# Feature-interaction tower: 2-field tiles with the maps held in PSUM

### Which function is being tuned?

```python
e = jnp.stack([tbl_0[ids[:, 0]], ..., tbl_38[ids[:, 38]]], axis=1)        # (1024, 39, 16)
...
    h = x
    for i, S in enumerate([128, 128, 128]):
        Fk = h.shape[1]                                                   # 39, 64, 64
        Wr = Ws[i].reshape(39, Fk, S)
        out = jax.nn.relu(jnp.einsum('bfd,bgd,fgs->bsd', x, h, Wr) + bs[i][None, :, None])
        if i != n_layers - 1:
            h, direct = (out[:, :S // 2], out[:, S // 2:])
        else:
            direct = out
        outs.append(direct)
    z = jnp.sum(jnp.concatenate(outs, axis=1), axis=-1)
...
h = jnp.concatenate([z, dense_ctx], axis=1)
h = jnp.maximum(h @ W_top1 + b_top1, 0.0)
h = jnp.maximum(h @ W_top2 + b_top2, 0.0)
y = h @ W_top3
```

### What was edited?

The kernel is written anew without loops on the engines. A tile of layers 1 and 2 now pairs 2 fields with all 64 maps: partitions 0 to 63 hold field i, 64 to 127 field 20+i. The maps are one operand for all 20 tiles of a layer; ScalarE writes them into both halves of a PSUM bank (hb), and VectorE reads them there. The field operand xa has 20 tiles, one buffer, and each op's rows for the next chunk are fetched in two 64-row transfers once layer 2 has used them. The order is layer 1 of chunk c, layer 0 of c+1, layer 2 of c. Split tiles are 3 + 6 + 6; their products go to PSUM (zd, one buffer), ScalarE rounds and VectorE subtracts from there. Product ops are of 3 or 2 tiles. The sums run per chunk and the MLP per 8 chunks, in pieces between the matmuls. The stores to x_rows move to SyncE.

```diff
-QI, QN = 5, 8
-RJ, RN = 4, 16
-SPLIT_OPS = ((1,), (0, 1), (0, 1))
-PLAIN_OPS = ((0,), (2, 3, 4), (2, 3, 4))
-PLAIN_RING, SPLIT_RING, ACC_RING = 4, 2, 4
+TILES = FP // 2
+D1, D2 = Op("dve", 0, 3), Op("dve", 3, 3)
+F1, F2, F3, F4, F5 = Op("plain", 6, 3), Op("plain", 9, 3), Op("plain", 12, 3), Op("plain", 15, 3), Op("plain", 18, 2)
+D0 = Op("dve", 0, 3)
+FA, FB = Op("plain", 3, 2), Op("plain", 5, 2)
+PRODUCTS = ((D0, FA, FB), (F1, D1, F2, F3, D2, F4, F5), (F1, D1, F2, F3, D2, F4, F5))
+MATMULS = ((FA, FB, D0), (F1, F2, D1, F3, F4, D2, F5), (F1, F2, D1, F3, F4, D2, F5))
+PLAIN_RING, SPLIT_RING, ACC_RING = 5, 4, 2
...
-        xa = sb("xa", [P, 2, QI, N])
-        hb = [sb(f"hb{n}", [P, RJ, N]) for n in (1, 2)]
+        xa = sb("xa", [P, TILES, N])
+        hb = [ps(f"hb{n}", [P, N]) for n in (1, 2)]
+        zd = ps("zd", [P, 3, N])
...
         @block.sync
+            def load_xa(c, op):
+                for q in range(2):
+                    sp.dma_start(xa[H * q:H * (q + 1), op.tile0:op.tile0 + op.tiles],
+                                 window(x_rows[c, TILES * q + op.tile0:TILES * q + op.tile0 + 1],
+                                        [[0, H], [1, op.tiles * N]])).then_inc(xa_loaded[op], 16)
...
+            for c in range(CHUNKS):
+                if c + 2 < CHUNKS:
+                    store_x(c + 2)
+                    for op in PRODUCTS[0]:
+                        product_done(0, c + 1, op)
+                    load_l0(c + 2, (0,))
+                if c + 1 < CHUNKS:
+                    for i, op in enumerate(PRODUCTS[2]):
+                        product_done(2, c, op)
+                        load_xa(c + 1, op)
+                        if c + 2 < CHUNKS and i in (3, 5):
+                            load_l0(c + 2, (1 if i == 3 else 2,))
...
         @block.vector
+                return (xa[:, op.tile0:op.tile0 + op.tiles, :],
+                        hb[layer - 1][:].unsqueeze(1).to_broadcast([P, op.tiles, N]))
+
+            def product(layer, c, op):
+                rows = rows_of(layer)
+                if layer > 0:
+                    dve.wait_ge(xa_loaded[op], 2 * 16 * (c + 1))
+                a, b = operands(layer, c, op)
+                if op.kind == "plain":
+                    n = PLAIN_NO[layer, c, op]
+                    if n >= PLAIN_RING:
+                        dve.wait_ge(used, USED_NO[PLAIN_OP[n - PLAIN_RING]] + 1)
+                    nc.vector.tensor_tensor(zp[0:rows, n % PLAIN_RING, 0:op.tiles], a, b, ALU.mult).then_inc(plain_ready, 1)
+                else:
+                    n = SPLIT_NO[layer, c, op]
+                    if n >= 1:
+                        dve.wait_ge(dve_low, n)
+                    nc.vector.tensor_tensor(zd[0:rows, 0:op.tiles], a, b, ALU.mult).then_inc(split_product, 1)
+
+            def low(layer, c, op):
+                rows, slot = rows_of(layer), SPLIT_NO[layer, c, op] % SPLIT_RING
+                dve.wait_ge(high_ready, SPLIT_NO[layer, c, op] + 1)
+                nc.vector.tensor_tensor(zl[0:rows, slot, 0:op.tiles], zd[0:rows, 0:op.tiles],
+                                        zh[0:rows, slot, 0:op.tiles].bitcast(F32), ALU.subtract).then_inc(dve_low, 1)
+
+            def layer0(c):
+                dve.wait_ge(l0_loaded, 16 * 2 * ROT * (c + 1))
+                product(0, c, D0)
+                product(0, c, FA)
+                product(0, c, FB)
+                low(0, c, D0)
+
+            def layer12(layer, c):
+                dve.wait_ge(hb_ready[layer - 1], c + 1)
+                product(layer, c, F1)
+                product(layer, c, D1)
+                product(layer, c, F2)
+                product(layer, c, F3)
+                low(layer, c, D1)
+                product(layer, c, D2)
+                product(layer, c, F4)
+                product(layer, c, F5)
+                low(layer, c, D2)
...
+            for c in range(CHUNKS):
+                layer12(1, c)
+                if c + 1 < CHUNKS:
+                    layer0(c + 1)
+                if c >= 1:
...
+                    sums(c - 1)
+                layer12(2, c)
...
         @block.scalar
+            def hidden(layer, c, src, rows):
...
+                relu(hb[layer][low_rows, :], src, rows, layer)
+                relu(hb[layer][high_rows, :], src, rows, layer).then_inc(hb_ready[layer], 1)
...
+            for c in range(CHUNKS):
+                if c >= 1:
+                    out2(c - 1)
+                high(1, c, D1)
+                if c + 2 < CHUNKS:
+                    copy_xt(c + 2)
...
+                high(1, c, D2)
...
+                if c + 1 < CHUNKS:
+                    high(0, c + 1, D0)
...
+                out1(c)
...
+                high(2, c, D1)
+                if c + 1 < CHUNKS:
+                    out0(c + 1)
+                high(2, c, D2)
```

More of the change, by code:

```diff
@@ L88, in count_before @@
[L88 to L102, removed]
@@ L105, in split_no, with __init__ @@
[L105 to L110, removed]
+BATCH_CHUNKS = 8
+NB = BATCH_CHUNKS * B
+BATCHES = CHUNKS // BATCH_CHUNKS
+STORES = 4
+class Op:
+    def __init__(self, kind, tile0, tiles):
+        self.kind, self.tile0, self.tiles = kind, tile0, tiles
+D1, D2 = Op("dve", 0, 3), Op("dve", 3, 3)
+F1, F2, F3, F4, F5 = Op("plain", 6, 3), Op("plain", 9, 3), Op("plain", 12, 3), Op("plain", 15, 3), Op("plain", 18, 2)
@@ new lines @@
+D0 = Op("dve", 0, 3)
+FA, FB = Op("plain", 3, 2), Op("plain", 5, 2)
+OPS = ((D0, FA, FB), (D1, D2, F1, F2, F3, F4, F5), (D1, D2, F1, F2, F3, F4, F5))
+L0_UV = {D0: (1, 1), FA: (0, 0), FB: (0, 2)}
+PRODUCTS = ((D0, FA, FB), (F1, D1, F2, F3, D2, F4, F5), (F1, D1, F2, F3, D2, F4, F5))
+MATMULS = ((FA, FB, D0), (F1, F2, D1, F3, F4, D2, F5), (F1, F2, D1, F3, F4, D2, F5))
+SPLITS = [sum(op.tiles for op in ops if op.kind != "plain") for ops in OPS]
+PLAINS = [sum(op.tiles for op in ops if op.kind == "plain") for ops in OPS]
@@ new lines, with numbered @@
+SPLIT_AT = (0, SPLITS[0], SPLITS[0] + SPLITS[1])
+LAYERS = [(0, 0)]
+for _c in range(CHUNKS):
+    LAYERS += [(1, _c)] + ([(0, _c + 1)] if _c + 1 < CHUNKS else []) + [(2, _c)]
+LAYER_NO = {layer: n for n, layer in enumerate(LAYERS)}
+def numbered(orders, kinds):
+    places = {}
+    for layer, c in LAYERS:
+        for op in orders[layer]:
+            if op.kind in kinds:
+                places[layer, c, op] = len(places)
+    return places
+PLAIN_NO = numbered(PRODUCTS, ("plain",))
+SPLIT_NO = numbered(PRODUCTS, ("dve",))
@@ L113, in build @@
+USED_NO = numbered(MATMULS, ("plain", "dve"))
+PLAIN_OP = {n: key for key, n in PLAIN_NO.items()}
+SPLIT_OP = {n: key for key, n in SPLIT_NO.items()}
+PLAIN_RING, SPLIT_RING, ACC_RING = 5, 4, 2
 def build(nc, io):
@@ L194, in build @@
-        split_used = sem("split_used")
+        dve_low = sem("dve_low")
+        used = sem("used")
         acc_copied = sem("acc_copied")
-        h_copied = sem("h_copied")
-        h_stored = [sem(f"h{n}_stored") for n in (1, 2)]
+        hb_ready = [sem(f"hb{n}_ready") for n in (1, 2)]
         r01_summed = sem("r01_summed")
         r2_summed = sem("r2_summed")
[L200 to L203, removed]
@@ L245, in hb_of, with rows_of @@
[L245 to L255, removed]
+        def rows_of(layer):
+            return ROWS0 if layer == 0 else P
+        raw = [flat(zp[0:ROWS0, 3])[:, 0:SPLITS[0] * S], zp[:, 1:3].rearrange("p r t n -> p (r t n)")[:, 0:SPLITS[1] * S],
+               wt12[:, 0:SPLITS[2] * S]]
@@ L286, in used @@
[L286 to L310, removed]
-                    load_hb(2, n2)
@@ new lines, in store_x, with load_l0 @@
+            def store_x(c):
+                sp.wait_ge(xt_copied, c + 1)
+                for start, half, es in ((0, 0, E), (0, 1, E), (FP, 0, 3), (FP, 1, 2)):
+                    row = start + half * GATHERS // 2
+                    sp.dma_start(window(x_rows[c, row:row + 1], [[B, HALF], [GATHERS * N, es], [1, B]]),
+                                 xt[:, c % 2, half, 0:es]).then_inc(x_stored[c % 2], 16)
+            def load_l0(c, some=range(ROT)):
+                if 0 in some:
+                    sp.wait_ge(x_stored[c % 2], STORES * 16 * (c // 2 + 1))
+                for r in some:
+                    sp.dma_start(lx[FP * r:FP * (r + 1)],
+                                 window(x_rows[c], [[N, FP], [FAR * N, 2], [1, N]])).then_inc(l0_loaded, 16)
+                    sp.dma_start(ly[FP * r:FP * (r + 1)],
+                                 window(x_rows[c, r:r + 1], [[N, FP], [ROT * N, 4], [1, N]])).then_inc(l0_loaded, 16)
@@ L330, in _ @@
-            step(edge_step(0), edge_step(1))
+            for n in (1, 2):
+                sp.dma_start(raw[n], flat(io[f"w{n}"][:, 0:SPLITS[n]])).then_inc(w_loaded[n], 16)
+                sp.dma_start(wp[n][:], io[f"w{n}"][:, SPLITS[n]:]).then_inc(wp_loaded[n], 16)
+            store_x(0)
+            load_l0(0)
+            for op in PRODUCTS[1]:
+                load_xa(0, op)
+            store_x(1)
+            for op in PRODUCTS[0]:
```

(205 more changed lines are left out.)

518 lines of the change are left out of this document (99 added, 419 removed).

### What does the profiler show before the change?

The page is one execution under the profiler, slowest core; times in us unless marked ns, Lnnn a source line. Parts: engine busy times, 40 slices in busy tenths (PEclk is TensorE's granted clock), DMA queues, the critical chain, the costliest instruction groups (busy, mean ns, idle before and its releaser), DMA issues.

```text
span 1397.1 us, 12753 instructions
## 1 busy us (share of the span) xinstructions
PE 1279.7 (92%) x4032; PEld 730.8 (52%) x4032; DVE 1231.7 (88%) x582; ACT 425.8 (30%) x412; POOL 547.8 (39%) x341
## 2 busy tenths in 40 slices
PE   0589999999999999999999999999999999899997
PEld 0245555555555555565555555556545555456555
DVE  0588899898999989899998989989898998989994
ACT  0232333233223323333332322333322332333221
POOL 7628810487007840088303880058600783000000
PEclk9899999999999999999999999999999999999998
DMA  5758765557765555676655676555677655567410
GB/s 124 168 145 178 155 126 106 126 116 146 149 144 115 110 136 116 144 155 117 124 118 123 135 155 142 104 124 115 138 144 150 117 107 136 111 144 152 105 34 1
DMA packets 110342, 176.56 MB, mean 126 GB/s; under 512 B 48126, under 2 KB 53478, under 8 KB 102135
## 3 DMA queue, kind: packets, MB, share of 16 engines
q1 hardware_dynamic: 59269, 160.92, 53.8%
q10 hardware_dynamic: 40594, 12.67, 4.4%
q0 software_dynamic: 10464, 2.79, 2.4%
HBM read 163.66 MB, written 12.65 MB: 126 GB/s over the span
## 4 chain that ended last, share of the span: by engine, by line
DVE 55%; issue 18%; DMA 16%; PE 7%; POOL 1%; DVEq 1%; ACT 1%; SPq 0%; ACTq 0%; POOLq 0%
DVE zl L424 21%; DVE zp L409 19%; DVE zs L418 15%; DMA xa<-x_rows 14%; PE acc L538 5%; POOL xg L354 1%; DMA xg<-in_table,index 1%; DMA hb<-x_rows 1%; PE h_ps L559 1%; DVE sum L430 1%; DMA hb<-h_rows 0%; ACT zh L627 0%; PE h_ps L551 0%; PE h_ps L549 0%; SPq L276 0%
## 5 line engine op out<-in xcount | busy, mean ns | idle before, releaser
L538 PE MATMUL acc<-zp,wp 128*128 128x512 f32 (+1 forms) x1792 | 806.1, 597 | 22.2 <-DVE zp L409 22.2
L354 POOL DMA_INDIRECT xg<-in_table,index x320 | 533.8, 1668 | 599.5 <-issue 517.6
L538 PEld LDWEIGHTS acc<-zp,wp 128*128 128x128 f32 (+1 forms) x1792 | 337.4, 191 | 391.1 <-issue 352.7
L627 ACT CAST zh<-zs 128x2048 fp32r<-128x2048 f32 (+1 forms) x160 | 290.6, 1817 | 761.4 <-DVE zs L418 721.8
L538 PE MATMUL acc<-zh,ws 128*128 128x512 f32 (+1 forms) x1216 | 449.7, 430 | 48.0 <-DVE zl L424 47.7
L409 DVE TENSOR_TENSOR zp<-xa,hb 128x2048 f32<-128x2048 f32 x189 | 431.5, 2283 | 0.0
L418 DVE TENSOR_TENSOR zs<-xa,hb 128x2048 f32<-128x2048 f32 x126 | 288.1, 2286 | 92.0 <-DMA xa<-x_rows 87.8
L424 DVE TENSOR_TENSOR zl<-zs,zh 128x2048 fp32r<-128x2048 f32 (+1 forms) x160 | 348.5, 2178 | 3.2 <-ACT zh L627 3.1
L538 PEld LDWEIGHTS acc<-zh,ws 128*128 128x128 f32 (+1 forms) x1216 | 229.0, 188 | 162.1 <-DVE zl L424 95.6
L538 PE MATMUL acc<-zl,ws 128*128 128x512 f32 (+1 forms) x608 | 238.5, 392 | 0.0
L538 PEld LDWEIGHTS acc<-zl,ws 128*128 128x128 f32 (+1 forms) x608 | 114.7, 189 | 41.8 <-issue 23.2
(11 more groups left out here) (29 smaller groups left out, 121.2 us busy)
## 6 DMA issues: line engine op xcount, KB each, us to landing
hb<-h_rows SPq DMA_DIRECT2D x63, 1024.0 KB
xa<-x_rows SPq DMA_DIRECT2D x160, 256.0 KB, 9.6
ly<-x_rows SPq DMA_DIRECT2D x93, 320.0 KB
lx<-x_rows SPq DMA_DIRECT2D x93, 160.0 KB
h_rows<-hst ACTq DMA_DIRECT2D x64, 128.0 KB, 2.3
xg<-in_table,index POOLq DMA_INDIRECT x320, 6.8
x_rows<-xt ACTq DMA_DIRECT2D x64, 40.0 KB, 1.6
wp<-in_w SPq DMA_DIRECT2D x2, 768.0 KB, 12.0
```

The lines of the kernel that those rows point to most:

```text
L354: nc.gpsimd.indirect_dma_start(xg[:, k, m, :], None, io["table"], bass.IndirectOffsetOnAxis(index[:, k, m:m + 1].bitcast(U32), 0)).then_in ...
L538: last = nc.tensor.matmul(out, w, z, start=(first and n == 0), stop=(final and n == len(passes) - 1))
L627: nc.scalar.copy(zh[0:rows, slot, 0:tiles], zs[0:rows, slot, 0:tiles]).then_inc(high_ready, 1)
```

### What were the times without the change?

| | before |
|---|---|
| time, median of 3 runs | 1396.96 us (1394.45 to 1398.36) |
| span of the profiled execution | 1397.1 us |
| TensorE busy (matmul) | 1279.7 us, 92% |
| TensorE weight loads | 730.8 us, 52% |
| VectorE busy | 1231.7 us, 88% |
| ScalarE busy | 425.8 us, 30% |
| GpSimd busy | 547.8 us, 39% |
| moved by DMA | 176.56 MB, mean 126 GB/s |

### What happened to the run time?

Change in run time: +12.5%.

The change takes the kernel from 1397.60 to 1571.99 us (1571.18 to 1576.21); the ratio is 1.1252, with a 95% interval of 1.1222 to 1.1282. The forecast was 1373 us, faster.

The account below looks back on a forecast made before the run. Field loads through the single xa buffer were taken as the limit: 105 us of start and end plus 31 periods of 40.9 us make 1373 us, 8 in 10 between 1305 and 1450.

Parts of the forecast that it names:

- where the limit lies: Loop through single xa: rows fetched after layer 2, wanted straight after in layer 1; field loads become the new limit.
- The terms around the loads: Per chunk: 1.7 us product, about 2 issue and latency, 2.8 last product and low, 7.5 layer 0 and sums.
- the engines: Per chunk TensorE needs 38.6 us, VectorE 36.5, perhaps 37.7; TensorE level with VectorE or just behind.
- the rate of the loads: Field rows and layer-0 operands, 5.24 plus 0.96 MB a chunk, pass at 240 GB/s in 25.8 us.
- gathers and stores: Passing in between the loads, they raise the chunk period from 39.8 to about 41 us.
- the start and the end: Start up to chunk 0's xa about 63 us, last layer 2 with the MLP about 42: 105 us.
- the slower side: Whole kernel: chance 0.35 that the change makes it slower.
- The rival: Loads keep 214 GB/s: 29 us a chunk, period 43.5 us, 1455 us, so slower; chance of slower 0.35.
- Operands in PSUM: VectorE products: PSUM operands might cost some 60 ns each (a guess), raising 36.5 to 37.7 us a chunk.

### Why was the prediction wrong?

**Main cause.** The kernel became slower because its field rows are fetched in pairs of 64-row transfers, each to one half of the partitions, and these move only 213 GB/s with all DMA engines busy. At that rate the single buffer of field operands cannot be refilled in the short time between layer 2 of one chunk and layer 1 of the next. With one transfer of 128 rows that alternates the two halves, of the same bytes from the same source rows, the kernel takes 1338.15 us instead of 1571.99, and VectorE's waits for the field rows fall from 256 to 0.2 us. (Its weights stay in the old order, so it contracts other pairs; the amount of work is the same.) Single 1-us slices of its loads reach 412 GB/s. The Trainium skill, SBUF — State Buffer, section Door 1: The DMA port swizzle, gives partitions 0 to 63 only 8 of 16 ports, about 218 GB/s at most. The traces agree: 213 GB/s for the halves, up to 412 for the whole.

What is shown is the shape of the transfer. That the half of the partitions is the reason is argued from this agreement, and one measurement speaks against it as the whole reason: in the kernel before, the loads of the maps filled all 128 partitions and still moved only 223 GB/s at a share of 0.96. The order in which a transfer takes its rows may matter too; no run separates the two.

**Right: where the limit lies.** The prediction said that the single buffer makes a loop through the loads: first issue in layer 2, last landing in layer 1, then layer 0 and the sums. The chain after shows just this loop. With the field rows fetched once and never again the kernel took 1350.46 us, so the loop is worth 222 us. Moving all layer-0 loads out of it, with no byte saved, brought 1474.38 us. The terms around the loads were right as well: 1.7 us for the first product, 3.0 for the last product and low (2.8 forecast), 7.5 for layer 0 and the sums.

**Right: the engines.** It took TensorE's need at 38.6 us a chunk and VectorE's at 36.5 to 37.7. With the field rows in 128-row transfers the period was 38.2 us (39.3 on the mean, with the three MLPs in the loop, which 38.6 leaves out) and TensorE made 96% of the chain. VectorE's busy time in the kernel after is 1187.3/32 = 37.1 us a chunk.

**Wrong: the rate of the loads.** This is the step that failed: the prediction took 240 GB/s, because well-filled slices of the kernel before showed 220 to 297 and larger rows should do better. Measured were 213 GB/s while all engines were busy and 145 in the last third of each round. The slices came mostly from transfers of another shape: they fill all 128 partitions, the new ones 64. The diff showed it, and the prediction did not ask what it does to the rate. Nor was the figure safe for the old shape, as the 223 GB/s of the maps show. From the first field issue to the start of the last product passed 634.84 - 600.93 = 33.9 us instead of 27.8 and 1.1 for gathers and stores, 5 us more. At 213 GB/s the prediction's 6.2 MB take 3.3 us longer than at 240; the slow last third accounts for the rest. The mean period became 46.6 us instead of 40.9, and 31 x 5.7 = 177 us of the miss of 199 lie there.

**The rest of the miss,** some 22 us, lies at the start and the end. Chunk 1's first layer-0 product starts at 77.94 us, after 10.6 us of waiting for its operands, behind stores that took 14.68 us to land while the first field rows passed. With 128-row transfers it starts at 64.78 us.

**Too low: the slower side.** The rival named the right cause, loads at the old mean of 214 GB/s, and that rate was right while the queue was full. Its sum is a little short: 29.0 instead of 25.8 us in a period of 40.9 makes 44.1 us and 1472 us, not 43.5 and 1455. And it left out the last third at 145 GB/s, with a share of 0.73. The cause of this third is not settled. Layer-0 operands come in transfers of 40 rows; split into 32 and 8 rows they keep the engines busy (a share of 0.99), but still 148 GB/s pass and the kernel took 1590.44 us, not less.

**What does not explain it.** Reading one row 64 times does not set the rate: with rows of their own the two halves took 1558.98 us, 0.8% less, and the whole transfer 1340.17. Nor is the short window alone the cause: two buffers for the last 8 of 20 tiles, and the layer-0 operands ahead of them, brought 1418.31 us with the queue at 0.87. That still is not the 1338 of the better transfer with one buffer.

### What carries over to other kernels?

When a change alters the shape of a transfer, which partitions it fills and in which order it takes its rows, the rate has to be priced anew. A rate read from transfers of another shape does not carry over, and all DMA engines can be busy at half the rate of a better shape (213 GB/s here, where slices of up to 412 were possible). A single buffer between two uses makes a loop, so its price is the bytes that must pass in the gap, divided by that rate; a mean share of the queue of 0.67, as here, does not show it. Layout and transfer belong together: here the two halves had to be interleaved over the partitions to come from their source rows in one fast transfer, since with the halves outermost the same rows took 3958.25 us. The consumer must be able to take them so.

### What did the runs show of the hardware?

- The same 128 rows in one transfer ran at up to 412 GB/s with 64 x 2 rows in the source, and at some 55 GB/s (3958.25 us) with 2 x 64.
- Busy DMA engines do not tell the rate: a 6 KB packet took 454 ns on the mean in the two 64-row transfers and 254 ns in the 128-row one, and 128-row loads of 8 KB packets took 562 ns (223 GB/s at a share of 0.96).
- Operands in PSUM cost VectorE next to nothing: a 3-tile product lasts 1.75 us with its map operand in PSUM and 1.76 with its result there too, as with all operands in SBUF before (1.75). The prediction had allowed 60 ns each.
- Late loads also cost TensorE its clock. After an idle time of 4.30 us for the last low of layer 1, its float32r passes started 0.43 us apart instead of 0.23, half speed (1.2 of 2.4 GHz); the granted clock from 684.1 to 690.2 us was 0.50. Over the run it was 0.945, and 0.989 to 0.997 with the 128-row transfers of shared rows. The loop of the loads felt little of it: VectorE waited 15.9 us in the whole run for new maps, which follow TensorE, and 256 us for field rows.
- Repeated reads of one DRAM row by 64 partitions showed no cost in the 128-row transfer (1338.15 us against 1340.17 with own rows), and at most 0.8% in the two halves (1571.99 against 1558.98).
